# A residual block with binary convolutions on eight cores: one half of the residual added by a DMA

## The chip, the cores and the metric

The kernel runs on the eight cores of one Trainium2 chip. The time is that of the slowest core in microseconds, as the device measures it. Each core has five engines with queues of their own (TensorE, VectorE, ScalarE, GpSimd and SyncE, which issues most DMAs), an on-chip memory of 128 partitions and a matmul output memory (PSUM). The engines wait for one another by semaphores.

## The reference

The input x has 32 images of 256 channels of 28 x 28. Two rounds do the same thing:

```
a1  = binary_activation(x)                     # sign(x), with a scale and a shift
out = batchnorm(conv3x3(a1, binarize(w1)))     # w1: sign of w minus its mean, times a scale plus the mean
out = out + x
x1  = maxout(out)                              # pos * relu(out) - neg * relu(-out), per channel
a2  = binary_activation(x1)
out = batchnorm(conv3x3(a2, binarize(w2))) + x1
out = maxout(out)
```

The batch norms take mean and variance over all images, so the first convolution must be finished for all images before any is normalized, and so must the second.

## The kernel before

Each core computes the whole first convolution (all 256 channels, since the second convolution needs them all) and 32 channels, its own, of the second; no data goes from core to core. A channel order rotated by the core's number puts its own channels first. 256 channels are two halves of 128 partitions: the lower half (o = 0) holds the core's own 32 channels in its first partitions, the upper half is o = 1.

The first phase (to about 265 us) convolves the images one after the other, keeps the sums as 16-bit integers in `conv` and collects the statistics. The second phase, which the change touches, goes image by image, m = 0 to 31, with `late` (four slots) holding the normalized image in fp32:

- TensorE spreads the terms of the box and edge sums over the channels into PSUM (`finish_spread`, L462), and for most upper halves also adds x there by an fp32 matmul with the identity (`finish_input`, L511).
- VectorE normalizes each half (`normalize`, L941): conv times scale plus the PSUM term, into `late`.
- GpSimd adds x to the lower half of `late` (`add_input`, L1156), and to the upper half of one image in four (`upper_by_pool`, L1160).
- ScalarE takes two signs of each half (`signs2`, L702 and L704), one for either slope of the maxout. VectorE takes the larger one (`larger_sign`, L947), which is the second convolution's input.
- SyncE loads x in halves into `xs` (three slots, L332), each as soon as its slot is used up, and copies the core's own 32 channels of the normalized image into `x1` (L366), for the residual at the end.

Images go in quads of four, since four images' 32 channels fill 128 partitions. Per quad there are further steps, all placed by hand in every engine's loop over m, with `g, step = (m - START) // QUAD, (m - START) % QUAD` and START = 6: the channel sums (TensorE L449, copied by VectorE L968), the box sums on GpSimd in three pieces (L1137 and L1139, L1144 and L1145, L1148), the second convolution (`products2`, L539, in pieces of 18 units), its copy out of PSUM (`copy_z2`, L962), its statistics (L987), and the maxout of the own channels (`own_branch` L953 and `own_maxout` L957). VectorE's order within a step is `larger_sign(m - 3)`, `normalize(m, 0)`, the quad's step, `normalize(m, 1)`, a second step. An engine does its list in order, so the lists set the order of the work; a slot of `late` is written again only when the signs and the own copy of the image four before are done:

```
if m >= V_SLOTS and o == 0:
    old = m - V_SLOTS
    dve.wait_ge(signs_done, old + 1)
    dve.wait_ge(own_moved[old % QUAD], 16 * (old // QUAD + 1))
```

After image 31 the loops run on for the quads' steps that are left. Then come the second batch norm's coefficients, the last maxout, and the stores.

Of the kernel before, what the change touches and what calls it, by code (L numbers as in the profile page):

```python
# [16 lines left out]
IMAGES, CHANNELS, SIDE = 32, 256, 28  # L17
# [26 lines left out]

START = 6

# [9 lines left out]

LAG = 3

W1_PARTS = 3
# [14 lines left out]
def binary_resnet_block(nc, x, w1, w2, params, ident16, rows16, const32, out):  # L74
# [5 lines left out]
    with ctx:  # L80
# [145 lines left out]
        def chan_bank(g):  # L226

            return prod[:, 1, 0, :] if g else term[:, 0, :]

        def upper_by_pool(m):  # L230

            return (m - START) % QUAD == QUAD - 1

# [14 lines left out]
        x_loaded = [sem(f"x_loaded{s}") for s in range(X_SLOTS)]  # L248
        half_loaded = [[sem(f"half_loaded{o}{s}") for s in range(X_SLOTS)] for o in range(HALVES)]
        zeroed = sem("zeroed")  # L250
# [34 lines left out]
        upper_added = sem("upper_added")  # L285
        own_moved = [sem(f"own_moved{j}") for j in range(QUAD)]
        signs_done = sem("signs_done")
# [35 lines left out]
        def _(sp):  # L323
# [5 lines left out]

            def load_half(m, o):  # L330

                sp.dma_start(xs[:, m % X_SLOTS, o, :], x[m, :, o * PIX:(o + 1) * PIX]).then_inc(  # L332
                    half_loaded[o][m % X_SLOTS], 16)

# [13 lines left out]
            for m in range(X_SLOTS):  # L348
                for o in (1, 0):
                    load_half(m, o)  # L350
            for m in range(IMAGES):
                g, j = m // QUAD, m % QUAD

                for o in (0, 1) if upper_by_pool(m) else (1, 0):
                    if o == 0:
                        sp.wait_ge(x_added, m + 1)
                    elif upper_by_pool(m):
                        sp.wait_ge(upper_added, m // QUAD + 1)
                    else:
                        sp.wait_ge(fin_term, 2 * m + 2)  # L360
                    if m + X_SLOTS < IMAGES:
                        load_half(m + X_SLOTS, o)
# [10 lines left out]
        def _(pe):  # L373
# [128 lines left out]
            def finish_input(m):  # L502

                if m:
                    pe.wait_ge(fin_used, 2 * m)
                else:

                    pe.wait_ge(stat_used, 2 * IMAGES - 1)
                pe.wait_ge(half_loaded[1][m % X_SLOTS], 16 * (m // X_SLOTS + 1))
# [119 lines left out]
        def _(act):  # L629
# [55 lines left out]
            def signs2(m):  # L685
# [111 lines left out]
        def _(dve):  # L797
# [136 lines left out]
            def normalize(m, o):  # L934
                slot = m % V_SLOTS
                dve.wait_ge(fin_term, 2 * m + o + 1)
                if m >= V_SLOTS and o == 0:
                    old = m - V_SLOTS
                    dve.wait_ge(signs_done, old + 1)
                    dve.wait_ge(own_moved[old % QUAD], 16 * (old // QUAD + 1))  # L940
                stt(late[:, slot, o, :].rearrange("p (r c) -> p r c", r=2),  # L941
# [8 lines left out]
            def own_branch(g):  # L950
                for j in range(QUAD):
                    dve.wait_ge(own_moved[j], 16 * (g + 1))
                ts(spare(g, 0), x1(g), 0.0, own_bend, ALU.max, ALU.mult).then_inc(straight_ready, 1)  # L953
# [149 lines left out]
        def _(pool):  # L1103
# [48 lines left out]
            def add_input(m):  # L1152
                slot = m % V_SLOTS
                pool.wait_ge(half_loaded[0][m % X_SLOTS], 16 * (m // X_SLOTS + 1))
                pool.wait_ge(fin_used, 2 * m + 1)
                tt(late[:, slot, 0, :], late[:, slot, 0, :], xs[:, m % X_SLOTS, 0, :], ALU.add).then_inc(x_added, 1)  # L1156
                if upper_by_pool(m):
                    pool.wait_ge(half_loaded[1][m % X_SLOTS], 16 * (m // X_SLOTS + 1))
                    pool.wait_ge(fin_used, 2 * m + 2)
                    tt(late[:, slot, 1, :], late[:, slot, 1, :], xs[:, m % X_SLOTS, 1, :], ALU.add).then_inc(upper_added, 1)  # L1160
# [95 lines left out]
```

## Time and profile before

The median of three runs is 454.18 us (453.33 to 455.75). The profiled execution took 455.13 us, of which the slowest core's instructions span 453.3 us.

| | busy us | share of the span |
|---|---|---|
| VectorE (DVE) | 411.7 | 91% |
| TensorE (PE) | 371.0 | 82% |
| ScalarE (ACT) | 341.4 | 75% |
| GpSimd (POOL) | 183.1 | 40% |

The eight cores span 449.8 to 453.3 us. The rows further down give an instruction's start, its duration, engine and line; an instruction's duration holds the time in which it stands still after it was issued, so the same operation with longer and shorter durations tells of something that it had to wait for inside. On one engine the next instruction is shown to start some 0.08 us before the last has ended.

### The profile page before, as it was taken

What the parts mean: (1) busy time and instruction counts of PE and PEld (TensorE: products, weight loads), DVE (VectorE), ACT (ScalarE), POOL (GpSimd) and SP (SyncE); (2) the same over time, 40 slices, a digit from 0 to 9 for tenths busy, and PEclk for the clock granted to TensorE, in tenths of its full rate; (3) what the DMA queues carried; (4) which work ended last, traced back from release to release, by engine and by line L of the source; (5) the groups of instructions that cost most, each with busy time, mean ns of one, the idle gap of its engine ahead of it and who ended that gap; (6) DMA issues with size and microseconds to landing.
All of it is one profiled execution on the core that took longest, in us unless ns stands there. A gap on an engine that the chain in (4) does not pass through costs nothing.

```text
span 453.3 us, 7897 instructions; the slowest of 8 cores (449.8 to 453.3 us)
## 1 busy us (share of the span) xinstructions
PE 371.0 (82%) x3025; PEld 182.7 (40%) x3025; DVE 411.7 (91%) x624; ACT 341.4 (75%) x430; POOL 183.1 (40%) x159
## 2 busy tenths in 40 slices
PE   0189699999999999999999647786979777695962
PEld 0055354555555555555555212233433333233531
DVE  6679998989989898998989976899899999999886
ACT  1888778788888787887866548888879778797155
POOL 7002105440040400304022007579979798797222
PEclk9999899999999999999999855699998999999987
DMA  8957242423424324322060006785865757641006
GB/s 208 338 179 257 71 144 72 143 79 135 143 74 140 119 95 143 107 107 73 3 211 1 0 1 176 232 238 157 230 205 161 219 172 205 185 147 28 3 35 248
DMA packets 18277, 62.19 MB, mean 137 GB/s; under 512 B 2624, under 2 KB 3008, under 8 KB 18112
## 3 DMA queue, kind: packets, MB, share of 16 engines
q1 hardware_dynamic: 17664, 61.45, 43.5%
q8 instruction: 24, 0.39, 0.4%
q10 hardware_dynamic: 576, 0.24, 0.3%
q14 instruction: 13, 0.11, 0.1%
HBM read 55.26 MB, written 3.21 MB: 129 GB/s over the span
## 4 chain that ended last, share of the span: by engine, by line
PE 48%; DVE 22%; POOL 16%; issue 8%; ACT 4%; DMA 1%; DVEq 0%; POOLq 0%
PE prod L496 37%; POOL late L1156 5%; DVE late L941 4%; PE term L462 3%; DVE conv L957 3%; PE prod L511 3%; POOL late L1160 3%; DVE q L947 2%; POOL hor L1144 2%; ACT conv L643 2%; POOL vert L1137 2%; POOL box L1148 2%; PE prod L539 2%; DVE late L911 1%; DVE late L896 1%
## 5 line engine op out<-in xcount | busy, mean ns | idle before, releaser
L496 PE MATMUL prod<-q,w1t 128*128 128x392 f16 (+3 forms) x1152 | 204.4, 331 | 0.9 <-ACT w1t L724 0.6
L496 PEld LDWEIGHTS prod<-q,w1t 128*128 128x128 f16 x1152 | 107.5, 98 | 85.1 <-issue 14.3
L1137 POOL TENSOR_TENSOR vert<-sums 128x420 f16<-128x420 f16 x15 | 18.1, 1204 | 179.2 <-ACT sums L682 179.2
L702 ACT ACTIVATE q<-late,small 128x784 f16<-128x784 f32 x64 | 66.2, 1034 | 26.7 <-DVE q L947 21.0
L1156 POOL TENSOR_TENSOR late<-late,xs 128x784 f32<-128x784 f32 x32 | 61.1, 1911 | 43.8 <-DVE late L941 42.4
L670 ACT ACTIVATE late<-prod 128x784 int16<-128x784 f32 x64 | 52.7, 824 | 28.1 <-PE prod L496 28.1
L941 DVE SCALAR_TENSOR_TENSOR late<-conv,small,prod 128x784 f32<-128x784 int16 x64 | 64.4, 1020 | 8.7 <-PE prod L462 8.7
L904 DVE TENSOR_TENSOR conv<-conv,late 128x1568 int16<-128x1568 int16 x64 | 66.6, 1041 | 0.1
L911 DVE SCALAR_TENSOR_TENSOR late<-conv,term 128x784 f32<-128x784 int16 x60 | 57.9, 965 | 9.5 <-PE term L462 7.9
L704 ACT ACTIVATE w1t<-late,small 128x784 f16<-128x784 f32 x64 | 65.7, 1027 | 0.0
L896 DVE SCALAR_TENSOR_TENSOR late<-late,prod 128x784 int16<-128x784 int16 x64 | 61.7, 965 | 3.6 <-ACT late L670 3.6
L675 ACT ACTIVATE late<-late 128x784 f32<-128x784 f32 x64 | 54.4, 850 | 3.6 <-DVE late L911 3.6
L638 ACT ACTIVATE q<-xs,small 128x1568 f16<-128x1568 f32 x32 | 54.0, 1687 | 0.0
L511 PE MATMUL prod<-xs,c 128*128 128x392 f32 x96 | 47.0, 622 | 5.7 <-DVE late L941 5.4
L947 DVE TENSOR_TENSOR q<-q,w1t 128x1568 f16<-128x1568 f16 x32 | 43.1, 1346 | 0.4 <-ACT w1t L704 0.4
L539 PE MATMUL prod<-q,w2t 128*32 128x378 f16 (+3 forms) x792 | 39.7, 340 | 3.2 <-DVE conv L962 3.2
L670 ACT ACTIVATE conv<-prod 128x784 int16<-128x784 f32 x32 | 26.4, 824 | 16.2 <-PE prod L496 16.2
L462 PE MATMUL prod<-box,place 64*128 64x392 f16 x136 | 24.3, 369 | 12.7 <-DVE late L941 11.2
L896 DVE SCALAR_TENSOR_TENSOR conv<-conv,prod 128x784 int16<-128x784 int16 x32 | 30.9, 965 | 0.5 <-ACT conv L670 0.4
L511 PEld LDWEIGHTS prod<-xs,c 128*128 128x128 f32 x96 | 19.5, 226 | 23.2 <-DVE late L941 12.3
L539 PEld LDWEIGHTS prod<-q,w2t 128*32 128x32 f16 x792 | 19.7, 99 | 17.9 <-issue 6.1
L462 PE MATMUL term<-box,place 64*128 64x392 f16 x120 | 20.6, 339 | 3.7 <-DVE late L911 3.7
(166 smaller groups left out, 375.4 us busy)
## 6 DMA issues: line engine op xcount, KB each, us to landing
xs<-x SPq DMA_DIRECT2D x32, 784.0 KB, 4.5
xs<-x SPq DMA_DIRECT2D x64, 392.0 KB, 4.3
conv<-late SPq DMA_DIRECT2D x32, 98.0 KB, 3.9
out<-conv SPq DMA_DIRECT2D x8, 392.0 KB, 2.6
conv<-w SPq DMA_DIRECT2D x6, 384.0 KB, 8.1
conv<-w SPq DMA_DIRECT2D x1, 1152.0 KB, 16.7
c<-const ACTq DMA_DIRECT2D x1, 128.0 KB, 9.4
masks<-rows SPq DMA_DIRECT2D x1, 98.0 KB, 16.2
```

What stands on the lines that cost most here:

```text
L462: last = nc.tensor.matmul(bank[:, r, 0:TILE], place[part, n % QUAD, o, :], box[part, n // QUAD, :], start=start, stop=True)
L496: last = nc.tensor.matmul(prod[:, i, r, 0:TILE].rearrange(rc, c=SIDE)[:, part[0], part[1]], w1c[:, GROUP_CHUNKS * i + c, :], window(n, h, ...
L511: nc.tensor.matmul(prod[:, 1, r, 0:TILE], ident32, xs[:, m % X_SLOTS, 1, TILE * r:TILE * r + TILE], start=True, stop=False)
L539: last = nc.tensor.matmul(z2_bank(g, r)[OWN * j:OWN * j + OWN, 0:TILE].rearrange(rc, c=SIDE)[:, part[0], part[1]], w2t[:, h, tap, :], wind ...
L670: nc.scalar.activation(to.rearrange("p (r c) -> p r c", r=2), prod[:, i, :, 0:TILE], ACT.Copy, scale=1.0 / PACK).then_inc(upper_ready, 1)
L702: nc.scalar.activation(inner(m)[:, o, :, :], late[:, slot, o, :].rearrange(rc, c=SIDE), ACT.Sign, bias=bias_sign[:, o:o + 1], scale=scale_ ...
L704: last = nc.scalar.activation(other_sign[:, m % 2, o * PIX:(o + 1) * PIX], late[:, slot, o, :], ACT.Sign, bias=bias_sign[:, o:o + 1], scal ...
L896: stt(to.rearrange("p (r c) -> p r c", r=2), up.rearrange("p (r c) -> p r c", r=2), -PACK, prod[:, i, :, 0:TILE], ALU.mult, ALU.add).then_ ...
L904: tt(whole, whole, hl[:, n % 2, i - 1, :, :].rearrange("p o f -> p (o f)"), ALU.add).then_inc(ready, 1)
L911: stt(z[:, o, :].rearrange("p (r c) -> p r c", r=2), conv[:, n, o, :].rearrange("p (r c) -> p r c", r=2), 1.0, bank[:, :, 0:TILE], ALU.mul ...
L941: stt(late[:, slot, o, :].rearrange("p (r c) -> p r c", r=2), conv[:, m, o, :].rearrange("p (r c) -> p r c", r=2), scale[:, o:o + 1], prod ...
L1156: tt(late[:, slot, 0, :], late[:, slot, 0, :], xs[:, m % X_SLOTS, 0, :], ALU.add).then_inc(x_added, 1)
```

## The change

The lower halves of the even images get x by a DMA that GpSimd issues and that adds to `late` where it lies; GpSimd adds the odd ones as before. SyncE then loads lower halves for the odd images alone, into slots counted over these. Whoever needs a lower half waits for the one or the other (`wait_lower`). START goes from 6 to 7, which puts every quad step one image later and makes the image whose upper half GpSimd adds an even one (m % 4 = 2, before 1). `larger_sign` runs for image m - 4 and not m - 3. The own channels' two steps on VectorE move from step 0 to step 2. The own copies are issued two images later (OWN_LAG), with eight semaphores in place of four.

```diff
-START = 6
+START = 7
+OWN_LAG = 2
+        def lower_by_dma(m):
+            return m % 2 == 0
+        pool_lowers = [m for m in range(IMAGES) if not lower_by_dma(m)]
+        def wait_lower(engine, m):
+            if lower_by_dma(m):
+                engine.wait_ge(lower_added[m % V_SLOTS], 16 * len([k for k in range(m % V_SLOTS, m + 1, V_SLOTS) if lower_by_dma(k)]))
+            else:
+                engine.wait_ge(x_added, pool_lowers.index(m) + 1)
...
+            def load_upper(m):
+                sp.dma_start(xs[:, m % X_SLOTS, 1, :], x[m, :, PIX:2 * PIX]).then_inc(upper_loaded[m % X_SLOTS], 16)
+            def load_lower(k):
+                sp.dma_start(xs[:, k % X_SLOTS, 0, :], x[pool_lowers[k], :, 0:PIX]).then_inc(lower_loaded[k % X_SLOTS], 16)
...
-            for m in range(IMAGES):
-                g, j = m // QUAD, m % QUAD
-                for o in (0, 1) if upper_by_pool(m) else (1, 0):
-                    if o == 0:
-                        sp.wait_ge(x_added, m + 1)
-                    elif upper_by_pool(m):
-                        sp.wait_ge(upper_added, m // QUAD + 1)
-                    else:
-                        sp.wait_ge(fin_term, 2 * m + 2)
-                    if m + X_SLOTS < IMAGES:
-                        load_half(m + X_SLOTS, o)
-                sp.wait_ge(fin_used, 2 * (QUAD * g + 1) + 2)
-                sp.dma_start(x1(g)[OWN * j:OWN * j + OWN, :], late[0:OWN, m % V_SLOTS, 0, :]).then_inc(own_moved[j], 16)
+            for k in range(IMAGES + OWN_LAG):
+                if k < IMAGES:
+                    if k in pool_lowers and pool_lowers.index(k) + X_SLOTS < len(pool_lowers):
+                        wait_lower(sp, k)
+                        load_lower(pool_lowers.index(k) + X_SLOTS)
+                    if upper_by_pool(k):
+                        sp.wait_ge(upper_added, k // QUAD + 1)
+                    else:
+                        sp.wait_ge(fin_term, 2 * k + 2)
+                    if k + X_SLOTS < IMAGES:
+                        load_upper(k + X_SLOTS)
+                if k >= OWN_LAG:
+                    m = k - OWN_LAG
+                    g, j = m // QUAD, m % QUAD
+                    wait_lower(sp, m)
+                    sp.wait_ge(fin_used, 2 * (QUAD * g + 1) + 2)
+                    sp.dma_start(x1(g)[OWN * j:OWN * j + OWN, :], late[0:OWN, m % V_SLOTS, 0, :]).then_inc(
+                        own_moved[m % (2 * QUAD)], 16)
...
-                for o in (0, 1) if upper_by_pool(m) else (1, 0):
+                for o in (0, 1) if upper_by_pool(m) and not lower_by_dma(m) else (1, 0):
                     if o == 0:
-                        act.wait_ge(x_added, m + 1)
+                        wait_lower(act, m)
...
-                if 0 <= m - 3 < IMAGES:
-                    larger_sign(m - 3)
+                if 0 <= m - 4 < IMAGES:
+                    larger_sign(m - 4)
                 if m < IMAGES:
                     normalize(m, 0)
-                if step == 0 and 0 <= g < QUADS:
+                if step == 2 and 0 <= g < QUADS:
                     own_branch(g)
...
-                if step == 0 and 0 <= g < QUADS:
+                if step == 2 and 0 <= g < QUADS:
                     own_maxout(g)
...
             def add_input(m):
                 slot = m % V_SLOTS
-                pool.wait_ge(half_loaded[0][m % X_SLOTS], 16 * (m // X_SLOTS + 1))
                 pool.wait_ge(fin_used, 2 * m + 1)
-                tt(late[:, slot, 0, :], late[:, slot, 0, :], xs[:, m % X_SLOTS, 0, :], ALU.add).then_inc(x_added, 1)
+                if lower_by_dma(m):
+                    pool.dma_start(late[:, slot, 0, :], x[m, :, 0:PIX], accum_op=ALU.add).then_inc(lower_added[slot], 16)
+                else:
+                    k = pool_lowers.index(m)
+                    pool.wait_ge(lower_loaded[k % X_SLOTS], 16 * (k // X_SLOTS + 1))
+                    tt(late[:, slot, 0, :], late[:, slot, 0, :], xs[:, k % X_SLOTS, 0, :], ALU.add).then_inc(x_added, 1)
```

## Rows read from the trace of the kernel before

**Rows 1.** Windows: stretch and its length, busy us of each engine, granted clock, DMA.
```profile
271.60:290.00 18.40, 13.26 (x34) 4.36 (x32) 12.40 (x14) 15.52 (x17) 10.99 (x6) 0.55 0.71 206
356.70:375.90 19.20, 14.86 (x192) 6.55 (x192) 19.20 (x20) 15.33 (x18) 16.07 (x11) 1.00 0.65 187
```

**Rows 2.** Timeline of VectorE in one quad: start us, duration us, engine, line, operation.
```profile
356.50 0.64 DVE L968 CAST sums<-term 128x480 f16<-128x480 f32 x1
357.06 1.01 DVE L941 SCALAR_TENSOR_TENSOR late<-conv,small,prod 128x784 f32<-128x784 int16 x1
358.00 1.41 DVE L947 TENSOR_TENSOR q<-q,w1t 128x1568 f16<-128x1568 f16 x1
...
360.28 0.55 DVE L962 COPY conv<-prod 128x392 f32<-128x392 f32 x1
...
361.23 1.01 DVE L941 SCALAR_TENSOR_TENSOR late<-conv,small,prod 128x784 f32<-128x784 int16 x1
362.17 1.77 DVE L947 TENSOR_TENSOR q<-q,w1t 128x1568 f16<-128x1568 f16 x1
...
365.74 1.02 DVE L987 BATCH_NORM_STATS2 zst<-conv 128x6 f32<-128x392 f32 x2
366.69 1.53 DVE L947 TENSOR_TENSOR q<-q,w1t 128x1568 f16<-128x1568 f16 x1
...
369.09 1.28 DVE L953 TENSOR_SCALAR conv<-conv,small 128x784 f32<-128x784 f32 x1
...
371.24 2.69 DVE L957 SCALAR_TENSOR_TENSOR conv<-conv,prm 128x784 f32<-128x784 f32 x1
373.84 0.96 DVE L947 TENSOR_TENSOR q<-q,w1t 128x1568 f16<-128x1568 f16 x1
374.73 1.02 DVE L941 SCALAR_TENSOR_TENSOR late<-conv,small,prod 128x784 f32<-128x784 int16 x1
```

**Rows 3.** Timeline of GpSimd in the same quad, columns as above.
```profile
356.72 1.87 POOL L1156 TENSOR_TENSOR late<-late,xs 128x784 f32<-128x784 f32 x1 [2.80 <-DVE late L941]
358.54 1.65 POOL L1137 TENSOR_TENSOR vert<-sums 128x420 f16<-128x420 f16 x1
...
361.23 1.87 POOL L1156 TENSOR_TENSOR late<-late,xs 128x784 f32<-128x784 f32 x1
...
365.54 1.85 POOL L1156 TENSOR_TENSOR late<-late,xs 128x784 f32<-128x784 f32 x1
367.34 2.61 POOL L1160 TENSOR_TENSOR late<-late,xs 128x784 f32<-128x784 f32 x1
...
371.25 1.84 POOL L1156 TENSOR_TENSOR late<-late,xs 128x784 f32<-128x784 f32 x1
```

**Rows 4.** Single lines over the whole span: duration ns min/median/max, first and last start us.
```profile
L957 DVE SCALAR_TENSOR_TENSOR conv<-conv,prm x8: 1035/2679/2685, 296.8 to 423.1; 128x784 f32<-128x784 f32 x8
L1137 POOL TENSOR_TENSOR vert<-sums x15: 903/911/1651, 42.8 to 416.0; 128x420 f16<-128x420 f16 x15
L1144 POOL TENSOR_TENSOR hor<-vert x15: 838/841/1577, 44.8 to 418.7; 128x392 f16<-128x392 f16 x15
```

**Rows 5.** DMAs: loads (L332), own copies (L366), one copy at 354.32.
```profile
L332 SPq DMA_DIRECT2D xs<-x x64: 327/328/1276, 224.4 to 401.5; - x64
DMA to landing us min/median/max: 3.0/4.3/8.2
...
DMA to landing us min/median/max: 2.1/3.9/6.5
...
conv<-late SPq DMA_DIRECT2D x1, 98.0 KB, 4.5
```

**Rows 6.** Timelines of VectorE and TensorE after the last image.
```profile
414.57 1.01 DVE L941 SCALAR_TENSOR_TENSOR late<-conv,small,prod 128x784 f32<-128x784 int16 x1
...
430.38 0.57 DVE L987 BATCH_NORM_STATS2 zst<-prod 128x6 f32<-128x392 f32 x1 [1.29 <-PE prod L550]
...
417.91 0.84 PE L539 MATMUL prod<-q,w2t 128*32 128x392 f16 x8 [3.19 <-DVE conv L962]
```

More of the change, by code:

```diff
@@ L248, in binary_resnet_block @@
         x_loaded = [sem(f"x_loaded{s}") for s in range(X_SLOTS)]
-        half_loaded = [[sem(f"half_loaded{o}{s}") for s in range(X_SLOTS)] for o in range(HALVES)]
+        upper_loaded = [sem(f"upper_loaded{s}") for s in range(X_SLOTS)]
+        lower_loaded = [sem(f"lower_loaded{s}") for s in range(X_SLOTS)]
+        lower_added = [sem(f"lower_added{s}") for s in range(V_SLOTS)]
         zeroed = sem("zeroed")
@@ L285, in binary_resnet_block @@
         upper_added = sem("upper_added")
-        own_moved = [sem(f"own_moved{j}") for j in range(QUAD)]
+        own_moved = [sem(f"own_moved{j}") for j in range(2 * QUAD)]
         signs_done = sem("signs_done")
@@ L328, in load_x @@
                     x_loaded[n % X_SLOTS], 16)
-            def load_half(m, o):
-                sp.dma_start(xs[:, m % X_SLOTS, o, :], x[m, :, o * PIX:(o + 1) * PIX]).then_inc(
-                    half_loaded[o][m % X_SLOTS], 16)
+            def load_upper(m):
+                sp.dma_start(xs[:, m % X_SLOTS, 1, :], x[m, :, PIX:2 * PIX]).then_inc(upper_loaded[m % X_SLOTS], 16)
+            def load_lower(k):
+                sp.dma_start(xs[:, k % X_SLOTS, 0, :], x[pool_lowers[k], :, 0:PIX]).then_inc(lower_loaded[k % X_SLOTS], 16)
             for o in range(HALVES):
@@ L348, in _ @@
             for m in range(X_SLOTS):
-                for o in (1, 0):
-                    load_half(m, o)
-            for m in range(IMAGES):
-                g, j = m // QUAD, m % QUAD
-                for o in (0, 1) if upper_by_pool(m) else (1, 0):
-                    if o == 0:
-                        sp.wait_ge(x_added, m + 1)
-                    elif upper_by_pool(m):
-                        sp.wait_ge(upper_added, m // QUAD + 1)
-                    else:
-                        sp.wait_ge(fin_term, 2 * m + 2)
-                    if m + X_SLOTS < IMAGES:
-                        load_half(m + X_SLOTS, o)
-                sp.wait_ge(fin_used, 2 * (QUAD * g + 1) + 2)
-                sp.dma_start(x1(g)[OWN * j:OWN * j + OWN, :], late[0:OWN, m % V_SLOTS, 0, :]).then_inc(own_moved[j], 16)
+                load_upper(m)
+                load_lower(m)
+            for k in range(IMAGES + OWN_LAG):
[5 more added lines that the diff above has]
+                        sp.wait_ge(upper_added, k // QUAD + 1)
+                    else:
+                        sp.wait_ge(fin_term, 2 * k + 2)
[8 more added lines that the diff above has]
+                        own_moved[m % (2 * QUAD)], 16)
             for g in range(QUADS):
@@ L508, in finish_input @@
                     pe.wait_ge(stat_used, 2 * IMAGES - 1)
-                pe.wait_ge(half_loaded[1][m % X_SLOTS], 16 * (m // X_SLOTS + 1))
+                pe.wait_ge(upper_loaded[m % X_SLOTS], 16 * (m // X_SLOTS + 1))
                 for r in range(2):
@@ L939, in normalize @@
                     dve.wait_ge(signs_done, old + 1)
-                    dve.wait_ge(own_moved[old % QUAD], 16 * (old // QUAD + 1))
+                    dve.wait_ge(own_moved[old % (2 * QUAD)], 16 * (old // (2 * QUAD) + 1))
                 stt(late[:, slot, o, :].rearrange("p (r c) -> p r c", r=2),
@@ L950, in own_branch @@
             def own_branch(g):
-                for j in range(QUAD):
-                    dve.wait_ge(own_moved[j], 16 * (g + 1))
+                for m in range(QUAD * g, QUAD * g + QUAD):
+                    dve.wait_ge(own_moved[m % (2 * QUAD)], 16 * (m // (2 * QUAD) + 1))
                 ts(spare(g, 0), x1(g), 0.0, own_bend, ALU.max, ALU.mult).then_inc(straight_ready, 1)
@@ L1153, in add_input @@
                 slot = m % V_SLOTS
-                pool.wait_ge(half_loaded[0][m % X_SLOTS], 16 * (m // X_SLOTS + 1))
                 pool.wait_ge(fin_used, 2 * m + 1)
-                tt(late[:, slot, 0, :], late[:, slot, 0, :], xs[:, m % X_SLOTS, 0, :], ALU.add).then_inc(x_added, 1)
+                if lower_by_dma(m):
[4 more added lines that the diff above has]
+                    tt(late[:, slot, 0, :], late[:, slot, 0, :], xs[:, k % X_SLOTS, 0, :], ALU.add).then_inc(x_added, 1)
                 if upper_by_pool(m):
-                    pool.wait_ge(half_loaded[1][m % X_SLOTS], 16 * (m // X_SLOTS + 1))
+                    pool.wait_ge(upper_loaded[m % X_SLOTS], 16 * (m // X_SLOTS + 1))
                     pool.wait_ge(fin_used, 2 * m + 2)
```

## The prediction

> **What bounds the kernel now.** I read the windows by stage first, to see which engine is full where; then VectorE's and GpSimd's timelines over one quad of images (four images, the unit in which the second phase repeats), to see what fills it; then the single lines' shortest durations, the DMA landings, and the last stretch of the phase. The second phase has three parts. From 271.6 to about 290 us VectorE is busy 12.4 of 18.4 us: TensorE, at a granted clock of 0.55, sets the pace there, and I leave that part as it is. From 299 to 414.3 us six quads take 19.2 us each; the window of one of them has VectorE busy 19.20 of 19.20 us (so have the next two and the one before), against 15.3 for ScalarE, 14.9 for TensorE and 16.1 for GpSimd [rows 1]. Then comes a stretch in which no image is normalized any more.
>
> VectorE is full, but not with its own work. Put its timeline beside GpSimd's [rows 2, 3]. The larger-sign operation (L947) takes 0.96 us at 373.84, when GpSimd is idle; at 358.00, 362.17 and 366.69 it takes 1.41, 1.77 and 1.53, and each time it ends about 0.83 after the GpSimd add that was under way when it began (the add of 356.72 ends at 358.59, L947 at 359.41; 361.23 ends at 363.10, L947 at 363.94; 365.54 ends at 367.39, L947 at 368.22). L957 begins at 371.24 beside the add of 371.25 and takes 2.69 where its shortest is 1.035 [rows 2, 4]. L953 begins at 369.09 inside the upper add (367.34 to 369.95) and ends 0.42 after it. L941 is never drawn out. So L947, L953 and L957 stand still while a GpSimd addition runs, and the addition behind stands still while they run (L1137 at 358.54 takes 1.65, its shortest is 0.903 [rows 3, 4]).
>
> Start to start, unhindered: L941 0.94 (357.06 to 358.00), L947 0.89 (373.84 to 374.73), L968 0.56; the L962 pair 0.95 and the L987 pair 0.95 (both from rows with the same pitch: 360.28 to 361.23, 365.74 to 366.69); L953 about 0.42, L957 about 0.88. A quad is 8 x 0.94 + 4 x 0.89 + 0.56 + 0.95 + 0.95 + 0.42 + 0.88 = 14.85 us. The other 4.3 us of the 19.2 are standing still, all behind the five adds of a quad: 0.45 + 0.81 + 0.57 (L947), 0.8 (L953), 1.65 (L957). This 4.3 is all that the change can win in a quad.
>
> **The change part by part.** I call the images of a quad by m mod 4; in the changed kernel step 0 is image 3, then 0, 1, 2.
>
> *Removed:* GpSimd's lower adds of images 0 and 2, 1.86 us each. Three adds stay: lower of 3, lower of 1, upper of 2 (upper_by_pool moves to image 2 with START = 7). The box sums stay, five shorter operations.
>
> *The new quad on VectorE*, zero at the start of image 3's upper normalization, GpSimd starting 0.14 after the end of what it waits for (356.58 to 356.72 [rows 2, 3]).
> Image 3's lower normalization ends at 0.08; its add runs 0.22 to 2.08. L947 of the next step is issued at 0.94 and waits for it: it ends at 2.91, a loss of 1.0.
> Image 0: L941 at 2.83, L968, L941, then L947 at 5.27. GpSimd issues the accumulating DMA at about 4.0, then L1137, which needs L968 and so runs 4.5 to 5.4: loss 0.15. L947 ends the step at 6.31.
> Image 1: leave out the first wait for now. L941, then L953 and the L962 pair, L941, L957. The add of image 1 stands behind L953 and ends as the second L941 is ending; L1144 (0.84 [rows 4]) follows directly, and L957 waits for it: loss 0.7. L1145 gets its turn after L957 and L947 waits for it: 0.8.
> Image 2: two L941, the L987 pair, then L947, while the upper add, started 0.14 after the second L941, still runs: 1.0.
> The losses are 1.0 + 0.15 + 0.7 + 0.8 + 1.0 = 3.65 instead of 4.3. Two adds of five go, but only 0.65 us of the standing still: the box sums move into the places where the adds were, and the remaining adds start right after a normalization and so reach into the next L947. Bounds: no loss taken away (0), or the two stretches that belong to the removed adds today, 0.81 + 1.65 = 2.46. I take 0.65, the worked schedule.
>
> *Own copies (L366), two images later in SP's queue.* Today SP issues an image's copy right after its adds. Now the copy of image m stands behind the loads of image m + 2 and what these wait for, and normalize(m + 4, 0) needs it landed. The tight one is image 1's: SP waits for the add of the next image 3 (2.08), issues that iteration's two loads (0.33 each, and a little between), and the copy at about 2.9. Landing takes 2.1 us at best, 3.9 in the median, 6.5 at worst, and 4.5 in the case where two loads were issued just before, as they will be [rows 5]. I take 4.2, between the median and that row: landed at 7.1, while VectorE is there at 6.31. Loss 0.8; bounds 0 (landing under 3.4) to 3.1 (6.5). All that waits behind this L941 on VectorE is the rest of the quad. Image 0's copy waits for the upper add of image 2 (ends 17.9) and one load, lands near 22.4, and is needed at 19.3 + 2.8 = 22.1: even. The copies of 2 and 3 have more than 4 us to spare.
>
> *The accumulating DMA.* No row shows one. Its issue on GpSimd lies between a load's issue on SP (0.33) and the add it replaces (1.86); up to 1.0 us it costs nothing, as L1137 waits for L968 and the upper add for the second L941; at 1.86 the upper add starts 0.85 later and the last L947 with it. I take 0.5, nearest to the issue rows: 0. Its landing: ScalarE asks for the lower half of image 0 some 12 us after it was normalized, SP for the half of image 2 about 8 us after. Loads land in 3.0 to 8.2 us, median 4.3 [rows 5], so I cost it at nothing; the step more between normalization and L947 is what hides it. Later than that, ScalarE's next signs and with them L947 would queue behind it, and SP's next loads. The Trainium skill ("Collectives: The Full Stack", section "The bandwidth ceiling") says that an adding transfer needs two source reads where a copy needs one and comes out at half the copy's rate. By it the two DMAs would take about one further load each of the sixteen engines' time, an estimate; no row here shows it, and the sum above does without it (the last rival says what it would do).
>
> *ScalarE and PE* keep their instructions; at 15.3 and 14.9 of 19.2 they have room. larger_sign(m - 4) waits for the signs that normalize(m, 0) waited for anyway. *SP's loads* wait for the same events, with lower halves three odd images ahead: nothing.
>
> Sum of a quad: 14.85 + 3.65 + 0.8 = 19.3, or 0.1 more than now; six quads: +0.7.
>
> *The tail.* Today the last L941 starts at 414.57, TensorE, idle for 3.19 us for copy_z2(5) (L962), goes on at 417.91, and works nearly through until L987 can begin at 430.38 [rows 6]. So some 3.2 us of VectorE's work lie from that L941 to the end of the copy, and 12.5 us follow. With every later step one image back, VectorE has between these two: L947 with its wait for image 31's add (0.94 + 1.89), L968 0.56, L947 0.89, L953 behind L1137 (1.4), the pair 0.95: 6.6 us. TensorE's 12.5 us are the same two quads of products. That is +3.4, after the loop, with nothing beside it. Bounds: 1.5 (no collisions in it) to 4.3.
>
> Total: +0.7 + 3.4 = +4.1. The profiled execution took 455.13 us (span 453.3 and 1.8 around it), 0.95 over the median of 454.18; against the median I forecast 458.3.
>
> **The rivals.**
> *Faster: the collisions go with the adds.* If image 1's copy lands within 3.4 us and GpSimd's shorter operations fall between VectorE's, the quad loses the 2.46 us of the two removed adds: 6 x 2.46 - 3.4 = -11.4, or 442.8; half of it gives -4.0, 450.2. For it: every stretch of today sits behind an add, none behind a box sum alone. Against it: the worked schedule. It decides from a quad of 18.6 us (3.4 / 6 below 19.2). Chance 0.2.
> *No change:* copies land near 3.5 us and the loop gains 0.3 to 0.8 a quad, which the tail eats: 452 to 456. Chance 0.2.
> *Much slower: the transfers.* The engines' share is 0.65 in a quad, 12.5 us for eight loads and four copies of 3,528 KB together, so 1.4 us a load [rows 1]. If an accumulating DMA takes two loads' time the share goes to about 0.8, with three to 0.95, and the copy, last in line, goes to its worst row of 6.5: it lands at 9.4, a loss of 3.1 a quad: 6 x 2.4 + 3.4 = +17.8 at worst, 472; half of it 463. The Trainium skill ("DMA: Bandwidth & Descriptors", section "Issuing engines are not separate DMA queues") has the DMAs of all issuing engines share the same sixteen, which is on this rival's side; no row of this stretch has two queues at work. Against it: loads of 4.3 us now at the same number of bytes. Chance 0.15.
>
> **How the numbers follow.** The forecast has 0.45, its own range 455.5 to 462. About 0.5% is 2.3 us, what a measurement of this kernel can tell from no change: under 451.9 faster, over 456.5 slower. Faster 0.2; same 0.2; slower 0.6 (0.45 and 0.15). The range reaches to the halves of the outer rivals: 450 to 466.
>
> **What would show it.** Right: GpSimd 5 to 6 us less busy in each quad, yet quads of 19.0 to 19.6; L947 still at 1.0 to 1.9 in three of four; an idle wait ahead of L941 that ends with a copy; about 19 us from the start of the last L941 to that of the last L987, not 15.8. Wrong: L947 at 0.96 throughout and quads under 18.6; or idle time ahead of L941 over 1.5 us a quad, with copies landing in 6 us or accumulating DMAs in over 10.

## The result, and the profile after

The changed kernel takes 473.12 us in the median (472.73 to 473.70) where the kernel before takes 454.35 in the same series: a ratio of 1.042 (95% interval 1.040 to 1.045), 4% slower. The forecast was 458.3 with a range to 466. The sign is right, and the size is not: +18.8 us came where +4.1 was expected. In some executions the cores of one die run slower; the time given below for the first experiment leaves two such runs out.

Lines have moved: L941 is now L963, L947 L969, L953 L975, L957 L979, L962 L984, L968 L990, L987 L1009 on VectorE; L1137 is L1159, L1144 L1166, L1145 L1167, L1148 L1170, L1156 L1182, L1160 L1186 on GpSimd, with the DMA's issue at L1178; the own copies are L387.

First where the time lies. Each kernel's slowest core is cut here at three instructions of VectorE's timeline: the ends of the upper normalizations of images 0, 11 and 31, and the start of the last L1009 (L987).

| us | image 0 to 11 | image 11 to 31 | tail |
|---|---|---|---|
| before | 46.9 | 95.1 | 14.8 |
| after | 48.0 | 108.3 | 18.1 |

What lies before image 0 and behind the tail is the same to 0.5 us. So the tail has its 3.3 us, as forecast, but the loop over images 11 to 31, some five quads, has 13.2 where 0.1 a quad was forecast (on the other cores this part takes 103.9 to 108.5). The page of the profile after names two places (line, engine, operation, count | busy us, mean ns of one | idle us before it, what ended most of it; then the DMA issues with KB each and median us to landing):

```profile
L963 DVE SCALAR_TENSOR_TENSOR late<-conv,small,prod 128x784 f32<-128x784 int16 x64 | 63.8, 1022 | 23.6 <-DMA conv<-late 16.6
L969 DVE TENSOR_TENSOR q<-q,w1t 128x1568 f16<-128x1568 f16 x32 | 57.1, 1786 | 0.0
L1178 POOL DMA_DIRECT2D late<-x x16 | 14.2, 890 | 54.1 <-DVE late L963 51.8
...
xs<-x SPq DMA_DIRECT2D x48, 392.0 KB, 4.6
late<-x POOLq DMA_DIRECT2D x16, 392.0 KB, 6.0
conv<-late SPq DMA_DIRECT2D x32, 98.0 KB, 4.5
```

VectorE stands idle for 16.6 us until an own copy has landed, and L969, 0.96 us when nothing is in its way [rows 2], takes 1.79 in the mean (1.35 before). One quad of the loop shows both. First its window on core 0 (columns as in [rows 1]), then VectorE's and GpSimd's timelines in it:

```profile
380.58:402.15 21.57, 16.40 (x193) 6.88 (x192) 20.09 (x20) 15.29 (x17) 13.16 (x11) 0.94 0.67 168
```

```profile
380.58 3.21 DVE L969 TENSOR_TENSOR q<-q,w1t 128x1568 f16<-128x1568 f16 x1
383.71 1.96 DVE L963 SCALAR_TENSOR_TENSOR late<-conv,small,prod 128x784 f32<-128x784 int16 x2
385.60 1.95 DVE L969 TENSOR_TENSOR q<-q,w1t 128x1568 f16<-128x1568 f16 x1
...
389.91 1.53 DVE L969 TENSOR_TENSOR q<-q,w1t 128x1568 f16<-128x1568 f16 x1
392.92 1.03 DVE L963 SCALAR_TENSOR_TENSOR late<-conv,small,prod 128x784 f32<-128x784 int16 x1 [1.48 <-DMA conv<-late]
...
396.29 1.55 DVE L979 SCALAR_TENSOR_TENSOR conv<-conv,prm 128x784 f32<-128x784 f32 x1
397.76 1.64 DVE L969 TENSOR_TENSOR q<-q,w1t 128x1568 f16<-128x1568 f16 x1
399.32 1.96 DVE L963 SCALAR_TENSOR_TENSOR late<-conv,small,prod 128x784 f32<-128x784 int16 x2
```

```profile
379.32 0.88 POOL L1178 DMA_DIRECT2D late<-x  x1 [2.32 <-DVE late L963]
379.92 2.15 POOL L1186 TENSOR_TENSOR late<-late,xs 128x784 f32<-128x784 f32 x1
381.73 1.21 POOL L1170 TENSOR_TENSOR box<-hor,sums 128x392 f16<-128x392 f16 x1
384.86 1.84 POOL L1182 TENSOR_TENSOR late<-late,xs 128x784 f32<-128x784 f32 x1 [1.92 <-issue]
388.78 0.88 POOL L1178 DMA_DIRECT2D late<-x  x1 [2.07 <-DVE late L963]
389.39 1.21 POOL L1159 TENSOR_TENSOR vert<-sums 128x420 f16<-128x420 f16 x1
```

The quad takes 21.57 us where it took 19.20 [rows 1]. The L969 of 380.58 takes 3.21: the upper add (379.92 to 382.07) had begun 0.66 us before it, and then the box sum's last piece (381.73 to 382.94) goes ahead as well, although L969 has been waiting since 380.58; L969 ends 0.85 after that. In the kernel before, the same step had a lower add (365.54 to 367.39) in front of the upper one; L947 began inside the lower add, ran behind it, ended at 368.22, and it was the upper add that stood still, 2.61 us long [rows 2, 3]. With the lower add handed to a DMA, nothing is left in front of the upper add for L969 to begin behind. Below, *the port* stands for whatever lets only one of these operations of VectorE and GpSimd run at a time.

This is no single case. On the eight cores of the changed kernel 40 of the 384 operations of L969, L975 and L979 begin before the end of one GpSimd operation and outlast the next one too. All 40, five on each core, are L969 behind this pair, with the DMA's issue right ahead of it. In the kernel before not one of the 384 does so.

The wait of 1.48 is for image 1's own copy. This row is of the DMAs between 387.5 and 388.1, the last column the us from issue to landing:

```profile
conv<-late SPq DMA_DIRECT2D x1, 98.0 KB, 5.2
```

In the tail, columns as in [rows 6], the three rows that answer to those:

```profile
425.69 1.96 DVE L963 SCALAR_TENSOR_TENSOR late<-conv,small,prod 128x784 f32<-128x784 int16 x2
...
445.77 0.57 DVE L1009 BATCH_NORM_STATS2 zst<-prod 128x6 f32<-128x392 f32 x1 [0.45 <-PE prod L572]
...
433.17 3.12 PE L561 MATMUL prod<-q,w2t 128*32 128x392 f16 x72 [1.16 <-DVE conv L984]
```

The last of the two normalizations begins 0.94 into its row, at 426.63. From there to the copy's end, when TensorE goes on, it is 6.5 us (3.3 before), and from there to the last statistics 12.6 (12.5 before).

### The profile page after: what moved, and what is told of

Same layout as the page of the kernel before. It is cut to its first block, busy times and chain, and to the rows that moved or that the text cites. A ratio compares the mean times of both kernels' runs of the same rounds, so it can differ in the third digit from the quotient of the medians.

```text
span 471.3 us, 7900 instructions; the slowest of 8 cores (465.5 to 471.3 us)
## 1 busy us (share of the span) xinstructions
PE 379.8 (81%) x3025; PEld 184.2 (39%) x3025; DVE 414.7 (88%) x624; ACT 341.4 (72%) x430; POOL 162.8 (35%) x159
## 3 DMA queue, kind: packets, MB, share of 16 engines
HBM read 55.26 MB, written 3.21 MB: 124 GB/s over the span
## 4 chain that ended last, share of the span: by engine, by line
PE 44%; DVE 26%; DMA 10%; issue 7%; POOL 5%; ACT 5%; SPq 1%; DVEq 0%; POOLq 0%; ACTq 0%
PE prod L518 36%; DMA conv<-late 9%; DVE late L963 6%; DVE q L969 5%; PE term L484 3%; POOL late L1182 3%; ACT conv L665 2%; DVE late L933 1%; DVE late L918 1%; PE prod L471 1%; DVE conv L926 1%; PE prod L561 1%; POOL conv L1209 1%; DVE zst L1009 1%; DVE conv L984 1%
## 5 line engine op out<-in xcount | busy, mean ns | idle before, releaser
L963 DVE SCALAR_TENSOR_TENSOR late<-conv,small,prod 128x784 f32<-128x784 int16 x64 | 63.8, 1022 | 23.6 <-DMA conv<-late 16.6
L1159 POOL TENSOR_TENSOR vert<-sums 128x420 f16<-128x420 f16 x15 | 16.1, 1073 | 181.1 <-ACT sums L704 179.6
L969 DVE TENSOR_TENSOR q<-q,w1t 128x1568 f16<-128x1568 f16 x32 | 57.1, 1786 | 0.0
L533 PE MATMUL prod<-xs,c 128*128 128x392 f32 x96 | 49.4, 648 | 4.2 <-DVE late L963 3.5
L484 PE MATMUL prod<-box,place 64*128 64x392 f16 x136 | 25.6, 386 | 23.2 <-DVE late L963 21.7
L561 PE MATMUL prod<-q,w2t 128*32 128x378 f16 (+3 forms) x792 | 41.9, 352 | 2.1 <-DVE conv L984 1.9
L1182 POOL TENSOR_TENSOR late<-late,xs 128x784 f32<-128x784 f32 x16 | 31.7, 1981 | 25.1 <-issue 18.2
L1178 POOL DMA_DIRECT2D late<-x x16 | 14.2, 890 | 54.1 <-DVE late L963 51.8
L533 PEld LDWEIGHTS prod<-xs,c 128*128 128x128 f32 x96 | 20.9, 242 | 24.8 <-DVE late L963 12.5
L484 PEld LDWEIGHTS prod<-box,place 64*128 64x128 bf16 x136 | 6.5, 95 | 54.6 <-DVE late L963 30.6
```

What stands on the lines that cost most here:

```text
L969: tt(inner(m), inner(m), other_sign[:, m % 2, :].rearrange("p (o r c) -> p o r c", o=HALVES, c=SIDE), ALU.max).then_inc(q2_ready, 1)
```

## The experiments

Three questions stood after the traces: whether the time goes into the moves or into the DMA, what a late copy costs, and what the box sum that goes ahead costs. Times of different kernels were taken beside the kernel before, which stood at 454.4 to 455.2 us throughout, so a difference between two kernels of different series is good to about 1 us.

**The moves alone** (`e1_moves_only`):

```diff
         def lower_by_dma(m):
-            return m % 2 == 0
+            return False
```

> The changed kernel with every lower half added by GpSimd again; all its moves stay (START 7, L947 four images back, own steps at step 2, own copies two images later). Theory (the moves cost the time, above all the own copies behind two images' loads, on which the normalization waits 1 to 1.5 us a quad): still 462 to 470 us, with waits of L963 for a copy. Rival (the accumulating DMA costs it: its 0.88 us issue on GpSimd, its transfer): 455 to 459, the tail's 3.4 us alone over the kernel before.

Measured: 468.4 and 469.4 us. So the moves alone cost some 14 us, inside the first theory. L963 is idle for 31.9 us, most of it for copies, on the page of this kernel:

```profile
L963 DVE SCALAR_TENSOR_TENSOR late<-conv,small,prod 128x784 f32<-128x784 int16 x64 | 64.4, 1025 | 31.9 <-DMA conv<-late 19.2
```

**The DMA alone** (`e2_dma_only`), with the steps of the images where they were before and the copies one image later:

```diff
-START = 7
+START = 6
-OWN_LAG = 2
+OWN_LAG = 1
-                if 0 <= m - 4 < IMAGES:
-                    larger_sign(m - 4)
+                if 0 <= m - 3 < IMAGES:
+                    larger_sign(m - 3)
-                if step == 2 and 0 <= g < QUADS:    (own_branch, own_maxout)
+                if step == 0 and 0 <= g < QUADS:
```

> The kernel before with the accumulating DMA for the even images' lower halves and without the moves: START 6, L947 three images back, own steps at step 0, own copies one image later (which the DMA's landing of some 6 us asks for). Theory (the moves cost the time): under 454, about 448, since VectorE loses two adds to stand behind and the tail is the old one. Rival (the DMA costs it): 462 or more, with L947 or ScalarE waiting for the DMA's landing.

Measured: 451.95 us, ratio 0.994 (0.992 to 0.996). The DMA by itself is worth some 3 us by this ratio: under 454, as the theory had it, but not the 448 that it held likely. Its page and two rows of its VectorE timeline show why: L969 is nearly free, but it now waits for ScalarE, which waits for the DMA's landing.

```profile
L969 DVE TENSOR_TENSOR q<-q,w1t 128x1568 f16<-128x1568 f16 x32 | 37.9, 1183 | 12.9 <-ACT w1t L726 12.9
...
364.59 0.98 DVE L969 TENSOR_TENSOR q<-q,w1t 128x1568 f16<-128x1568 f16 x1 [2.69 <-ACT w1t L726]
...
368.32 1.00 DVE L969 TENSOR_TENSOR q<-q,w1t 128x1568 f16<-128x1568 f16 x1
```

**The copy first** (`e3_copy_first`), the changed kernel with SyncE's block for the own copy moved to the head of the iteration, ahead of the loads and the waits of image k:

```diff
             for k in range(IMAGES + OWN_LAG):
+                if k >= OWN_LAG:
+                    (the copy of image k - OWN_LAG)
                 if k < IMAGES:
                     (waits and loads)
-                if k >= OWN_LAG:
-                    (the copy of image k - OWN_LAG)
```

> The changed kernel with one thing moved: in SyncE's loop an image's own copy is issued ahead of that iteration's loads and of the waits that these have, not behind them. Theory (late copies are what the normalization waits for): the 16 us in which L963 waits for a copy go, quads fall from 21 to about 19.5, 458 to 462 us. Rival (VectorE's standing still at GpSimd's operations is all of it, and the wait for copies only takes up time that would be lost there): 470 to 474.

Measured: 459.69 us, ratio 1.010 (1.008 to 1.012): 13.4 us back, and inside its theory. From image 0 to 11 it takes 41.9 us, from 11 to 31 101.5 (48.0 and 108.3 with the late copies). On its page the wait for copies is gone and L969 is as slow as ever:

```profile
L963 DVE SCALAR_TENSOR_TENSOR late<-conv,small,prod 128x784 f32<-128x784 int16 x64 | 64.0, 1021 | 11.1 <-PE prod L484 10.0
...
L969 DVE TENSOR_TENSOR q<-q,w1t 128x1568 f16<-128x1568 f16 x32 | 57.2, 1786 | 0.1
```

**The box sum held back** (`e4_box_waits`), the changed kernel with a wait on GpSimd until its own upper add is done:

```diff
                 if step and 0 <= g < QUADS - 1:
+                    if m < IMAGES and upper_by_pool(m):
+                        pool.wait_ge(upper_added, m // QUAD + 1)
                     box_sums(QUADS + g, step - 1)
```

> The changed kernel with one wait more: GpSimd waits for its own upper add to be complete before it issues the box sum L1170 that follows. In the changed kernel L969 (L947 before) stands still behind both, 3.2 us. Theory (after a DMA issue GpSimd's next operation is already waiting when one ends, and goes ahead of VectorE's): with the wait VectorE gets in between, L969 takes about 2.0 in that place, quads fall by 1.2, 464 to 467 us. Rival (VectorE loses to whatever GpSimd has next, wait or not, or the copies hold the quad anyway): 472 to 474.

Measured: 470.50 us, 2.6 less than the changed kernel; both expectations missed. The mechanism is there, in the rows of GpSimd and VectorE in one quad: the box now gets the port behind L969 (its 1.55 holds the wait), and L969 takes 2.33, the upper add's part, instead of 3.21.

```profile
381.01 2.14 POOL L1186 TENSOR_TENSOR late<-late,xs 128x784 f32<-128x784 f32 x1
381.67 2.33 DVE L969 TENSOR_TENSOR q<-q,w1t 128x1568 f16<-128x1568 f16 x1
...
383.23 1.55 POOL L1170 TENSOR_TENSOR box<-hor,sums 128x392 f16<-128x392 f16 x1
```

In the changed kernel the box goes ahead of L969 in five quads of a core, 0.9 us each, so 4.4 in all; 2.6 arrived, or 3.5 when each of the two kernels is taken against the kernel before of its own series.

**Both repairs** (`e5_both`), the edits of the last two together.

> The changed kernel with both repairs: the own channels' copy issued ahead of the iteration's loads and their waits, and the box sum held back until GpSimd's upper half is added. If the two waits that these repairs remove are separate prices, their gains add: the copy order alone gave 13.4 us and the box wait alone 2.6 us, so 473.1 - 13.4 - 2.6 = 457.1; theory 456 to 458, VectorE's line 969 near 1670 ns in the mean (as with the box wait alone) and almost no wait for a copy. Rival: the quad is then set by ScalarE and GpSimd's chain, and the second repair gives nothing on top: 459 to 460.

Measured: 455.38 us, ratio 1.002 (1.0005 to 1.003). Slightly below the theory: with the copies in time, the box's wait gives 4.3 us where it gave 2.6 beside late copies. Taken against the kernel before of each series these are 3.7 and 3.5, so that the late copies took part of this gain back is not shown. The two repairs together return nearly all of the 18.8 us.

**The own steps early** (`e6_own_early`), the copy first and `own_branch` and `own_maxout` at step 0 again.

> The changed kernel with the copy issued ahead of the loads, and in addition the own channels' two VectorE steps put back at step 0 of an image group, as in the kernel before (START stays 7, so they stand one image later than before). It tells whether the place of these two steps has a price of its own. Theory: where they stand now (step 2) they come in the image in which VectorE also copies a second-phase result and GpSimd's box sum and upper add hold the port, so putting them back shortens the 20.1 us quads by some 0.8 us, six of them about 4 to 5 us: 455 to 457. Rival: the place of these steps costs only through the copy that they wait for, which is gone already: 459 to 460, no difference from the copy order alone.

Measured: 457.38 us, 2.3 below the copy first alone and 0.4 above the theory's bound. The place of these steps has a price in the loop, as the theory had it: images 11 to 31 take 95.7 us on the slowest core, 5.8 less than with the copy first alone. But images 0 to 11 take 1.2 more (43.1) and the tail 2.3 more (20.4).

**A small transfer** (`e7_small_transfer`), the changed kernel with 16 of the 784 columns in each accumulating DMA; x is left out of the other columns of these halves.

```diff
-pool.dma_start(late[:, slot, 0, :], x[m, :, 0:PIX], accum_op=ALU.add)
+pool.dma_start(late[:, slot, 0, 0:16], x[m, :, 0:16], accum_op=ALU.add)
```

> The changed kernel with every accumulating DMA cut to 16 of the 784 columns of its half, so that the lower half of x of the even images is not added in the other columns. The instruction is still issued by GpSimd and still waited for, but moves a fiftieth of the bytes. Theory: what the DMA costs here is its issue (0.88 us of GpSimd and the box sum that goes ahead behind it), not its bytes; the time stays at 470 to 473, and line 969 stays near 1790 ns. Rival: the bytes delay the own channels' copies on the shared queues; with them gone the copies land near 3.9 us again (before) and VectorE's wait for them shrinks: 464 to 468.

Measured: 470.44 us. The bytes are worth 2.7 us of the 18.8; the rest stays without them, and L969 stays slow (mean 1842 ns), passed over 40 times on the eight cores, as in the changed kernel. On its page the DMA still takes 3.9 us to land with 8 KB:

```profile
late<-x POOLq DMA_DIRECT2D x16, 8.0 KB, 3.9
```

**The moves with the copy first** (`e10_moves_copy_first`), no accumulating DMA, and the copy at the head of the iteration.

> The moves alone (no accumulating DMA), with the copy issued ahead of the loads. Beside the changed kernel with that order (459.7 us) it tells what the accumulating DMA itself is worth once no copy is late. Theory: the DMA does what it was said to do, the lower add of image 2 of a quad off the port, and that is worth 1 us or so a quad: without it 463 to 468. Rival: its issue and the box sum that goes ahead behind it cost as much as the add did: 458 to 461.

Measured: 453.50 us, ratio 0.9985 (0.997 to 1.000). Both expectations missed, and this is the run that turned the story: with the copies in time the moves cost nothing in all, the DMA adds some 6 us to them, and they had looked like the costly half only because of the copies. Its rows for the step of the upper add (GpSimd's, then VectorE's):

```profile
367.24 1.86 POOL L1182 TENSOR_TENSOR late<-late,xs 128x784 f32<-128x784 f32 x1 [1.90 <-issue]
369.06 2.59 POOL L1186 TENSOR_TENSOR late<-late,xs 128x784 f32<-128x784 f32 x1
...
368.92 1.01 DVE L969 TENSOR_TENSOR q<-q,w1t 128x1568 f16<-128x1568 f16 x1
```

L969 begins at the end of the lower add, ahead of the upper one, as before the change: 1.01 us, and the upper add bears the wait. As in the kernel before, no operation of L969, L975 or L979 on any core outlasts two of GpSimd's; the moves alone have none either.

That gave a new theory: not the DMA is the loss but the image it is given to. With START = 7 the even images are steps 1 and 3 of a quad, and step 3 holds the upper add and the box; with START = 6, as in the DMA alone, they are steps 0 and 2.

**The odd images by DMA, copy first** (`e11_odd_copy_first`):

```diff
         def lower_by_dma(m):
-            return m % 2 == 0
+            return m % 2 == 1
```

> The moves with the copy issued ahead of the loads (453.5 us with every lower half added by GpSimd, 459.7 us with those of the even images by DMA), now with the lower halves of the odd images by DMA. With START 7 the even images are the ones in whose step GpSimd adds the upper half and finishes the box sum, and in the 451.95 us kernel with START 6 they are the other two. Theory: the DMA costs only where its issue stands right ahead of the upper add, since the box sum behind it then takes the port ahead of VectorE's waiting line 969; on the odd images it stands ahead of short sums and is worth what it was said to be, so that the time falls below the 453.5 us without it: 450 to 453, line 969 under 1500 ns in the mean. Rival: the DMA costs its issue and its landing wherever it stands: 457 to 460, and line 969 stays at 1800 ns or above.

Measured: 451.33 us, ratio 0.992 (0.991 to 0.994), as the theory had it: 8.4 less than with the even images. Its page, and the same step as above:

```profile
L969 DVE TENSOR_TENSOR q<-q,w1t 128x1568 f16<-128x1568 f16 x32 | 39.5, 1234 | 0.3 <-ACT w1t L726 0.3
...
369.60 1.86 POOL L1182 TENSOR_TENSOR late<-late,xs 128x784 f32<-128x784 f32 x1 [2.80 <-issue]
371.42 2.59 POOL L1186 TENSOR_TENSOR late<-late,xs 128x784 f32<-128x784 f32 x1
...
371.28 1.01 DVE L969 TENSOR_TENSOR q<-q,w1t 128x1568 f16<-128x1568 f16 x1
```

**The odd images by DMA, copies as changed** (`e12_odd`), the one edit above in the changed kernel.

> The changed kernel with one edit: the odd images' lower halves by DMA instead of the even ones'. The copies stay where the change put them. Theory: the two losses are separate, a late copy (some 13 us of the 18.7) and the box sum that goes ahead behind an even image's DMA (some 6 us); the edit takes away the second alone: 465 to 469. Rival: the copies are late because the quad is stretched, and with the stretch gone they come in time: 453 to 460.

Measured: 476.69 us, ratio 1.047 (1.045 to 1.050); both expectations missed. L969 is quick again, and VectorE waits the time away in front of L963:

```profile
L963 DVE SCALAR_TENSOR_TENSOR late<-conv,small,prod 128x784 f32<-128x784 int16 x64 | 63.9, 1023 | 38.5 <-DMA conv<-late 28.7
...
L969 DVE TENSOR_TENSOR q<-q,w1t 128x1568 f16<-128x1568 f16 x32 | 40.6, 1270 | 0.3 <-ACT w1t L726 0.3
```

16.5 us less in L969 (57.1 to 40.6), 14.9 more idle ahead of L963 (23.6 to 38.5). The six kernels with START = 7 and lag 4 side by side, in us:

| lower halves by DMA | copy behind the loads | copy first |
|---|---|---|
| none | 468.4 | 453.5 |
| even images | 473.1 (the change) | 459.7 |
| odd images | 476.7 | 451.3 |

The same six by stage, each on its slowest core (cut as in the table of the result):

| us | image 0 to 11 | image 11 to 31 | tail |
|---|---|---|---|
| none, copy behind the loads | 48.8 | 103.6 | 18.8 |
| even, copy behind the loads | 48.0 | 108.3 | 18.1 |
| odd, copy behind the loads | 55.6 | 104.0 | 19.8 |
| none, copy first | 43.8 | 93.3 | 18.9 |
| even, copy first | 41.9 | 101.5 | 18.1 |
| odd, copy first | 49.2 | 86.4 | 18.1 |

Going from the even images to the odd ones shortens images 11 to 31 by 15.1 us with the copies in time, and by 4.3 with late ones: beside late copies most of that gain is lost in front of L963. In images 0 to 11 the odd images take 7 to 8 us more on these cores, whatever the copies do, and with late copies their kernel is the slowest of all. What they lose there was not separated: L963 waits for copies and for TensorE. The moves with the copies in time cost 4.1 us in the tail, about as forecast, and win 4.9 ahead of it.

**Every lower half by DMA**, once with the steps as before (`e8_all_by_dma`: the DMA alone, `lower_by_dma` always true, the box's wait) and once with those of the change (`e9_all_repaired`: both repairs, `lower_by_dma` always true).

> The kernel with START 6, sign lag 3 and own steps as before (451.95 us with every second lower half by DMA), now with every lower half by an accumulating DMA and the box sum held back until the upper half is added; no lower half is loaded by SyncE any more. If GpSimd's port time on the lower adds is what a quad still pays for, two more adds of some 1.8 us leave the port for two issues of 0.9 us: a gain of about 1 us a quad, 444 to 448. Rival: a lower half comes 6 to 7 us behind its issue instead of some 2 us behind its start, so that ScalarE waits for each image, not for every second: 452 to 458.

> The changed kernel with both repairs (455.4 us so) and, as in the 450.7 us kernel, every lower half by an accumulating DMA. If the two remaining lower adds of GpSimd are what a quad of the repaired kernel still pays for, two adds of 1.8 us become two issues of 0.9 us: some 1.5 to 2.5 us off each quad of 19.15 us, with the later steps giving ScalarE time for the landing: 442 to 448. Rival: the waits for the landing of 6 to 7 us and the own copies behind them take the gain back: 450 to 455.

Measured: 450.68 us (ratio 0.992, 0.990 to 0.994) and 450.56 us (0.992, 0.989 to 0.995). The first lies between its theory and its rival, the second on its rival. In the first, ScalarE waits 20.7 us for the landings:

```profile
L725 ACT ACTIVATE q<-late,small 128x784 f16<-128x784 f32 x64 | 66.2, 1035 | 23.7 <-DMA late<-x 20.7
```

These two, the odd images and the DMA alone lie within 1.4 us of one another, which their intervals hardly tell apart: all four beat the kernel before by some 0.6 to 0.8%.

## Why the prediction was wrong, step by step

**What bounds the loop: right.** VectorE's standing still behind GpSimd sets the quad; what a quad loses was to be counted from the order in which the two engines begin.

**The schedule: right in order, wrong at one step and in the price of an issue.** Against the forecast's times, with zero at the start of image 3's upper normalization (383.71 + 0.94 = 384.65): the add of image 3 was to run 0.22 to 2.08, and ran 0.21 to 2.05; L969 was to end at 2.91, and ended at 2.90; the next was to be issued at 5.27, and began at 5.26. The terms, forecast and measured in the quad of 380.58 (start to start, less the 0.89 of an unhindered L969, 0.88 of L979 and 0.42 of L975):

| us a quad | forecast | measured |
|---|---|---|
| L969 behind the upper add | 1.0 | 2.24 |
| L969 behind the add of image 3 | 1.0 | 0.97 |
| L969 behind L1159 | 0.15 | 0.56 |
| idle for image 1's copy | 0.8 | 1.48 |
| L979 behind L1166 | 0.7 | 0.59 |
| L969 behind L1167 | 0.8 | 0.67 |
| L975 | 0 | 0.11 |
| sum | 4.45 | 6.62 |

With the quad's own work of 14.85 the measured sum makes 21.47 of the 21.57. (The 0.88 of L979 is the forecast's; the shortest L957, 1.035 [rows 4], less the 0.08 is 0.95. That moves 0.07 from the standing still to the own work and leaves the sum.) The sums differ by 2.17; over six quads that is 13 of the 14.7 us that the forecast lacked, an estimate from this one quad.

The step that failed is "the upper add, started 0.14 after the second L941, still runs: 1.0". The add does start about there (379.92; the second L963 ends at 379.71), but it takes 2.15 and not 1.86; with its later start that is 0.36 of the 1.24 that are missing. And the forecast let VectorE have the port between two operations of GpSimd, as it always had it in the kernel before, while here the box sum goes ahead: 0.9. The held-back box shows this part (3.21 to 2.33), the moves with the copy first show the whole step without a DMA issue (1.01 once a lower add stands in front again). The forecast held that an issue of up to 1.0 us costs nothing. It takes 0.88, but L1159 behind it takes 1.21 where 0.90 was set down [rows 4], and L969's 0.56 behind L1159 is the same mistake once more. GpSimd was to be 5 to 6 us less busy in a quad; it is 2.9 less (13.16 against 16.07 [rows 1]), and its two issues take 1.8 of what the two adds left free.

**The own copy: right mechanism, mis-sized, and priced in too few places.** The copy was to be issued at 2.9 and was (387.64 is 2.99); it took 5.2 us to land and not 4.2. The forecast charged this one copy in six quads, 0.8 each, and kept 3.1 as its bound. The copy first puts the true price at some 13 us: 6.8 in images 11 to 31, and 6.1 in images 0 to 11, the part that the forecast left "as is". There, copies in time would even have made it 5 us faster than before (41.9 against 46.9), which the forecast did not see either.

**The DMA's landing: right.** It takes 6.0 us in the median, and the steps of image m - 4 hide it: in the changed kernel ScalarE is seen to wait for it once in the whole phase, 3.0 us on the slowest core. Where that cover is taken away, in the DMA alone, ScalarE and through it L969 wait (12.9 us).

**The tail: right.** +3.3 against +3.4, with 6.5 us of VectorE's work and 12.6 of TensorE's where 6.6 and 12.5 were written.

**The rivals.** "Much slower: the transfers" had the size (472) by another road: copies at their worst row and engines short of time. Its place, the copy, was right. Its cause was not: the engines' share is 0.67 in the quad above, not 0.8, and with a fiftieth of the bytes 470.4 us are left; that its size came out is luck. The Trainium skill ("Collectives: The Full Stack", section "The bandwidth ceiling") has an adding transfer of a collective at half the rate of a copy, since the add needs two source reads. The engines' time agrees with it: on the page of the changed kernel (packets, MB, share of the sixteen engines' span) GpSimd's queue, q0, takes nearly twice as much of it for a byte as SyncE's, q1. By that rule alone the gain or loss would lie in the bytes, and of the 18.8 us they are 2.7.

```profile
q1 hardware_dynamic: 15360, 55.03, 37.0%
q0 software_dynamic: 2304, 6.42, 8.4%
```

"The collisions go with the adds" was wrong for the change as made. The odd images come near it when the copies are in time: L969 at 1.23 in the mean, and 86.4 us from image 11 to 31 on the slowest core (95.1 before).

**What stays open.** Why GpSimd's next operation goes ahead behind a DMA's issue is not shown by any run, only that it does. That the late copies make a loop of fixed latency, so that time which VectorE gains is waited away, is argued from the two tables and holds for a part of the gain only; no run changed the landing alone. With the odd images and late copies the copies also land later (median 5.7 us, 4.5 with the even ones), and how much of the 28.7 us of waiting for them that makes was not separated. Why the odd images lose 7 to 8 us in images 0 to 11 is open too.

## What to carry to other kernels

Before an add is taken off a port that two engines share, look at what stood right behind it: the next operation of that engine now starts earlier, and the other engine, which used to begin inside the removed one and go next, waits for it instead. Give the DMA the piece that has short operations or idle time behind it. When a step is issued some images later, its transfer's latency must be set against every place where its result is awaited, the start of the phase too; late transfers can swallow much of what else the change wins (10.8 of 15.1 us in images 11 to 31 here), so edits should be tested with them repaired, and read stage by stage, as a gain in one stage can hide a loss in another.

## What the runs showed of the hardware

A DMA issue of GpSimd takes 0.88 us in these rows (mean 890 ns over 16), 392 KB added in place land 6.0 us after it in the median, 8 KB 3.9, against 4.6 for a load of 392 KB. Behind such an issue GpSimd's next operations are recorded as beginning before the one in front has ended (381.73 against 382.07), and VectorE's waiting L969 is passed over once: 40 times on the eight cores with 392 KB, 40 times with 8 KB, and never in the three kernels without such a DMA. The Trainium skill ("SBUF — State Buffer", section "Who interferes with whom") says that whoever issues first gets the shared pair of ports for its whole instruction, and the other blocks. In the moves without a DMA the rows agree: L969 starts at 368.92, the upper add at 369.06, and L969 is done in 1.01 us. Behind the DMA's issue they do not: L969 is recorded from 380.58 on, the box sum from 381.73, and the box sum is done first.
